# One-hot tiles on VectorE, experts' weight banks emptied by ScalarE, waits moved to the banks that need them

## The chip, the cores and the metric

The kernel runs on one core of a Trainium2 chip, in one launch. The metric is the device time of one execution in microseconds (us). Engines: PE is TensorE, PEld its weight loads, DVE is VectorE, ACT is ScalarE, POOL is GpSimd, SP is SyncE. Each has its own queue of instructions, executed in order, and waits on semaphores for the others.

## What is computed

For x of 8 x 256 x 128, all in float32: a layer norm, then an attention block with a layer norm of its own (16 heads of 64, two null keys and values per head, l2-normalized queries and keys, ALiBi slopes, causal) and a mixture of experts (8 experts of width 256, the best two per token, one shared expert), both added to x.

```python
xn = _layernorm(x)
x = x + attn(xn, ...) + ffn(xn, ...)
# ffn, routed part
probs = sigmoid(xt @ router_w.T + routing_bias)
topk_p, topk_idx = top_k(probs, 2);  topk_p /= sum(topk_p)
w = zeros((T, E)).at[arange(T)[:, None], topk_idx].add(topk_p)
h = silu(einsum('th,eih->tei', xt, wg)) * einsum('th,eih->tei', xt, wu)
routed = einsum('te,teh->th', w, einsum('tei,ehi->teh', h, wd))
```

## The kernel before

The program has four stages on the same core. The order of each engine's instructions is written out by hand, engine by engine; semaphores tie them together.

**Setup and routing.** The 2048 tokens are 16 tiles of 128. Both layer norms are made (xn1, xn2), written to DRAM (norm_x) and turned by PE through banks 4 and 5 (`tokens_turned(0)` to `(11)`, L1019; ScalarE empties them in `turned_out`, L572). The logits are on PE, and a long chain of small VectorE instructions finds the best two experts of each token, and the slot of each of the 4096 pairs in a list sorted by expert, which has 39 tiles of 128 slots (`slot`, L821). The list must be inverted, to know the token of each slot (`tok`). For this a slot number is split into a tile (hi) and a place (lo). Thirty-two one-hot tiles of the place, `sl_lo`, are multiplied on PE with `sl_val` (L1065), and VectorE adds and casts the result (L847, L848). VectorE makes the first sixteen of the one-hot tiles (L835), POOL the other sixteen (L436, semaphore lo_b). Then VectorE makes `tile_expert`, the expert of each tile (L837 to L840).

**Weights.** Fourteen groups of weights are transposed by PE into banks 0 to 3 (`transpose_group`, L1002; group n goes to bank n % 4 and waits until group n - 4 was emptied): 0 to 7 are gate and up of an expert each, 8 to 11 the down projections of two experts each, 12 and 13 those of the shared expert. `split_group` empties the banks: of 0 to 7 the even ones on ScalarE (L562), all others on VectorE (L756, L759), group 12 on both, as a high and a low part. Groups 0 to 3 (EARLY) stand before `tokens_turned(8)`, the rest behind the inversion. ScalarE rounds the attention's weights to a high part (L596, L597), VectorE takes the difference as their low part wq_lo and wkv_lo (L859, L860), ahead of `split_group(4)`. The norm of the null keys is worked out by VectorE right behind `tok` (L849 to L855), POOL (`nr`, L438) and VectorE again (L865).

**Products ahead and experts.** After that comes a part of the first batch's attention, `entry("ahead")` on each engine: eight products of queries and keys (L998 to L1000), their squares and copies on ScalarE, row norms on VectorE, powers and scaling on POOL. Then `nulls()`, eight matmuls of PE (L1078) whose result goes through ScalarE to VectorE (`unull`, L869). Then the experts' loop over the 39 tiles: gather (`gather`, an indirect DMA issued by POOL, ring of RX = 8, L443), transpose (L1213), gate and up (L1228), gate on ScalarE and VectorE, transpose (L1220), down (L1239), store by SP (L357). These are five steps apart in a software pipeline; ScalarE empties each PSUM bank. POOL's queue is: `nr`, gathers 0 to 7, norms and scaling of products 0 to 3, then product 4 to 7 each with four gathers behind it, then the 15 other gathers. PE enters the loop only after waits for both side banks, `slots_ready` and `un_ready`, and loads the first tile's expert number into a register.

**Batches.** Eight batches of attention, shared expert and sum, in which PE, VectorE and ScalarE are nearly always busy. POOL gathers the experts' results there, four indirect DMAs in each batch (L520).

Of the kernel before, what the change touches and what calls it, by code (L numbers as in the profile page):

```python
# [10 lines left out]
ALU = mybir.AluOpType  # L11
ACT = mybir.ActivationFunctionType
AX = mybir.AxisListType
# [6 lines left out]
E, I, TOPK = 8, 256, 2  # L20
# [7 lines left out]
SIM_SCALE = 8.0  # L28
# [13 lines left out]
def build(nc, a, out):  # L42


    with ExitStack() as ctx:
# [110 lines left out]
        def three_d(n, m):  # L156
# [48 lines left out]
            "chain", "slots_ready", "digits", "hi_ready", "lo_a", "lo_b", "inv_ps", "tok_ready", "xn_out", "w_ps", "w_hi", "w_lo", "w_act", "wraw_hi", "wraw_lo",  # L205
# [59 lines left out]
        def count(part, i, until=HEADS):  # L265

            return sum(1 for job in part_jobs(part, i) if job[0] < until)
# [38 lines left out]
        def head_at(part, s, lag):  # L306
# [7 lines left out]
                   [egu[:, e, :]], "gu" if e % 2 else "act") for e in range(E)]  # L314
        groups += [([raw_d[:, e, c * P:(c + 1) * P] for e in (e2, e2 + 1) for c in range(2)],
                    [ed[:, e2:e2 + 2, :].rearrange("p e n -> p (e n)")], "d") for e2 in range(0, E, 2)]
# [55 lines left out]
        def _(pool):  # L372
# [61 lines left out]
            pool.wait_ge(g.digits, 1)  # L434
            for n in range(flat // 2, flat):
                gp.tensor_scalar(sl_lo[:, n, :], iota_l[:], lo_f[:, n:n + 1], None, ALU.is_equal).then_inc(g.lo_b, 1)  # L436
# [303 lines left out]
        def _(dve):  # L740
# [3 lines left out]
            def link(ins):  # L744
                chain[0] += 1
                ins.then_inc(g.chain, 1)
                dve.wait_ge(g.chain, chain[0])
# [28 lines left out]

            dve.wait_ge(g.rstd_ready, 2)
            dve.wait_ge(g.lg_ps, 4)
            dve.wait_ge(g.small_in, 16 * 8)
# [54 lines left out]
            for n in range(flat // 2):  # L834
                ve.tensor_scalar(sl_lo[:, n, :], iota_l[:], lo_f[:, n:n + 1], None, ALU.is_equal).then_inc(g.lo_a, 1)  # L835
# [8 lines left out]
            for n in range(EARLY):  # L844
                split_group(n)
            dve.wait_ge(g.inv_ps, 1)
            link(ve.reduce_sum(tok_f[:], bank[7][:, 0:2 * SLOT_TILES].rearrange("p (k n) -> p n k", k=2), AX.X))  # L847
            ve.tensor_copy(tok[:], tok_f[:]).then_inc(g.tok_ready, 1)  # L848
            link(ve.tensor_tensor(nsq[:], nraw[:, 0, :], nraw[:, 0, :], ALU.mult))  # L849
            link(ve.reduce_sum(nss[:], nsq[:], AX.X))  # L850
            ve.tensor_scalar(nsm[:], nss[:], L2_EPS2, None, ALU.max).then_inc(g.n_sm, 1)
            link(ve.tensor_scalar(kdim[:], qsc[:], SIM_SCALE, None, ALU.mult))
            ve.tensor_tensor(kdim[:], kdim[:], ksc[:], ALU.mult).then_inc(g.kdim_ready, 1)
            ve.tensor_copy(nv2[:, 0, :], nraw[:, 1, :]).then_inc(g.n2_ready, 1)
            ve.tensor_copy(nv2[:, 1, :], nraw[:, 1, :]).then_inc(g.n2_ready, 1)  # L855
            dve.wait_ge(g.xhi, 2)
            ve.tensor_tensor(xs2[0][1], xn2T[:, 0:SEQ], xs2[0][0].bitcast(F32), ALU.subtract).then_inc(g.xlo, 1)
            dve.wait_ge(g.wraw_hi, 2)
            ve.tensor_tensor(wq[1][:], raw_w[:, 0:INNER], wq[0][:].bitcast(F32), ALU.subtract).then_inc(g.wraw_lo, 1)  # L859
            ve.tensor_tensor(wkv[1][:], raw_w[:, INNER:3 * INNER], wkv[0][:].bitcast(F32), ALU.subtract).then_inc(g.wraw_lo, 1)  # L860
            for n in range(EARLY, len(groups)):
                split_group(n)
            dve.wait_ge(g.n_r, 1)
            for i in range(2):
                ve.tensor_scalar(nk2[:, i, :], nraw[:, 0, :], nr[:, 0:1], None, ALU.mult).then_inc(g.n2_ready, 1)  # L865
# [127 lines left out]
        def _(pe):  # L993
# [66 lines left out]
            pe.wait_ge(g.rw_ev, 1)  # L1060
            pe.wait_ge(g.hi_ready, 2)
            for k, made in enumerate((g.lo_a, g.lo_b)):
                pe.wait_ge(made, flat // 2)
                for n in range(k * flat // 2, (k + 1) * flat // 2):
                    ins = te.matmul(bank[7][:, 0:2 * SLOT_TILES], sl_lo[:, n, :], sl_val[:, n, :, :].rearrange("p k n -> p (k n)"),  # L1065
                                    start=n == 0, stop=n == flat - 1)
            ins.then_inc(g.inv_ps, 1)
            for n in range(EARLY, len(groups)):
                transpose_group(n)
# [14 lines left out]
            pe.wait_ge(g.wraw_lo, 2)  # L1084
# [4 lines left out]
            def side_job(job, b):  # L1089
                kind, c, w, t, i, n = job  # L1090
                nb = b + 1
                tt = slice(t * P, (t + 1) * P)


                if n > 0:
                    pe.wait_ge(left[i], n)
                if kind == "kq":
                    pe.wait_ge(g.xlo, 2 if isinstance(b, int) and b < 0 else 2 * nb + 2 - w)
                    ins = three(side[i][:], [x[:, tt] for x in (xs2 if w else xs1)[nb % 2]],
                                [x[:, c * 512:(c + 1) * 512] for x in (wq if w else wkv)], True, True)  # L1100
                if kind == "tr":
                    src = (qtok if w else ktok)[t]
                    pe.wait_ge(g.kqn, 8 * (b if c else nb) + nth(c, w, t) + 1)
                    for q in range(4):
                        p = 4 * c + q
                        ins = te.transpose(side[i][:, q * P:(q + 1) * P], src[:, p * P:(p + 1) * P], ident[:])  # L1106
                if kind == "v":
                    pe.wait_ge(g.xlo, 2 * (b if c else nb) + 2)
                    ins = three(side[i][:], [x[:, tt] for x in xs1[(b if c else nb) % 2]],
                                [x[:, INNER + c * 512:INNER + (c + 1) * 512] for x in wkv], True, True)  # L1110
                if kind == "sh":
                    pe.wait_ge(g.xlo, 2 * b + 2)
# [77 lines left out]

            pe.wait_ge(g.tok_ready, 1)
# [4 lines left out]
            for i in range(2):  # L1196
                if count("ahead", i):
                    pe.wait_ge(left[i], count("ahead", i))
            pe.wait_ge(g.slots_ready, 2)
            pe.wait_ge(g.un_ready, 1)  # L1200

            def expert_of(n):
                return pe.value_load(tile_expert[0:1, bass.ds(n, 1)], min_val=0, max_val=E - 1)

            def experts():
                e_of = {0: expert_of(0)}
                for st in range(SLOT_TILES + 5):
# [7 lines left out]
                    if n is not None:  # L1215
                        pe.wait_ge(g.m_h, n + 1)
                        if n >= 2:
                            pe.wait_ge(g.m_hT, n - 1)
                        for c in range(2):
                            ins = te.transpose(bank[4 + n % 2][:, c * P:(c + 1) * P], mh[n % RH][:, c * P:(c + 1) * P], ident[:])  # L1220
                        ins.then_inc(g.m_hps, 1)
# [10 lines left out]
                    if n is not None:  # L1232
                        pe.wait_ge(g.m_hT, n + 1)
                        if n >= 2:
                            pe.wait_ge(g.m_yev, n - 1)
                        w = ed[:, bass.ds(e_of[n], 1), :].rearrange("p o n -> p (o n)")
# [39 lines left out]
```

## Time and profile before

| | |
|---|---|
| three runs | 476.31, 474.17, 476.16 us; median 476.16 |
| the profiled execution | 477.23 us, its span 475.2 us |
| busy | PE 421.2 us (89%), DVE 355.0 (75%), ACT 347.3 (73%), POOL 323.9 (68%) |
| setup, routing, weights | 0 to 57.5 us |
| products ahead | 57.5 to 70.3 us |
| experts' loop | 70.3 to about 150 us |
| eight batches | about 150 to 475 us |
| granted TensorE clock, mean | 0.96 |

A row of a timeline has start, duration, engine, line, operation, output <- inputs, shape, count, and in brackets the idle time before it and what ended it. The chain of waits goes back from the last instruction to what released it; a piece of it is work, or a wait. "Issue" is time in which an engine waited for nothing that the profile shows. The small inputs' DMAs were all issued by 6.8 us, the weights' by 16 us.

### The profile page before, as it was taken

How to read it: one execution, taken by the hardware profiler on the slowest of the kernel's cores; microseconds unless marked ns; L12 is line 12 of the kernel's file. 1: busy time of each engine (PE TensorE's matmuls, PEld its weight loads, DVE VectorE, ACT ScalarE, POOL GpSimd, SP SyncE). 2: the span in 40 equal slices, each digit the busy share in tenths (PEclk: the TensorE clock that was granted, in tenths of full speed). 3: DMA queues.
4: the chain of work that ended last, by engine and by line, in shares of the span. 5: the costliest groups of instructions: out<-in, count | busy, mean ns of one | idle time of the engine just before them, and what ended most of it. 6: DMA issues, size and time to landing. Idle time of an engine off the chain costs nothing.

```text
span 475.2 us, 10668 instructions
## 1 busy us (share of the span) xinstructions
PE 421.2 (89%) x2946; PEld 320.0 (67%) x2946; DVE 355.0 (75%) x1385; ACT 347.3 (73%) x1053; POOL 323.9 (68%) x488
## 2 busy tenths in 40 slices
PE   3853679995998799999999999999999999999986
PEld 3753546653666577777777777777777677777764
DVE  5695754442452788898988889889898988989694
ACT  3460275643666778998997998899799899989774
POOL 4797898874501577878877877887887777786400
PEclk9995798996999989999999999999999999999999
DMA  7930101222321000001001001000100100100100
GB/s 211 350 95 1 30 15 40 72 69 57 68 50 51 1 18 8 2 20 27 1 2 45 2 3 34 13 1 11 38 0 2 46 1 1 30 19 2 45 2 12
DMA packets 21368, 17.75 MB, mean 37 GB/s; under 512 B 2984, under 2 KB 18896, under 8 KB 21184
## 3 DMA queue, kind: packets, MB, share of 16 engines
q1 hardware_dynamic: 18224, 12.39, 8.8%
q0 software_dynamic: 2272, 4.66, 4.4%
q8 instruction: 26, 0.43, 0.4%
q14 instruction: 30, 0.25, 0.2%
q10 hardware_dynamic: 816, 0.03, 0.1%
HBM read 12.41 MB, written 4.65 MB: 36 GB/s over the span
## 4 chain that ended last, share of the span: by engine, by line
PE 65%; DVE 13%; ACT 7%; POOL 5%; issue 5%; another core or an unknown queue 3%; DMA 2%; DVEq 0%; SPq 0%; ACTq 0%; POOLq 0%
PE bank L1158 8%; PE bank L1146 7%; PE bank L1228 7%; PE bank L1106 6%; PE bank L1136 6%; PE bank L998 5%; PE bank L1000 5%; PE bank L999 4%; PE bank L1181 4%; PE bank L1239 3%; DVE arena_b L927 3%; POOL arena_a L436 3%; PE bank L1137 3%; DVE arena_b L912 2%
## 5 line engine op out<-in xcount | busy, mean ns | idle before, releaser
L691 ACT ACTIVATE arena_b<-arena_b,nmx 128x130 f32<-128x130 f32 (+1 forms) x256 | 115.2, 461 | 8.5 <-DVE nmx L912 7.6
L912 DVE CUSTOM_DVE_ANT_0 arena_b<-bank,bias 128x130 f32<-128x130 f32 (+1 forms) x256 | 81.6, 356 | 19.6 <-PE bank L1158 10.3
L927 DVE TENSOR_SCALAR arena_b<-arena_b,rden 128x130 f32<-128x130 f32 (+1 forms) x256 | 81.4, 366 | 4.5
L469 POOL TENSOR_TENSOR arena_b<-arena_b,rnorm 128x512 f32<-128x512 f32 x64 | 66.8, 1044 | 19.8 <-DVE arena_b L927 13.5
L456 POOL TENSOR_TENSOR rpow<-ssm,mhalf 128x8 f32<-128x8 f32 x32 | 52.5, 1641 | 26.5 <-DVE ssm L900 26.4
L1146 PE MATMUL bank<-ident,arena_b 128*128 128x128 f32 x384 | 65.4, 280 | 4.7 <-DVE arena_b L927 4.1
L1158 PE MATMUL bank<-arena_a 64*128 64x130 f32 (+1 forms) x512 | 60.2, 354 | 0.9 <-ACT arena_a L656 0.8
L453 POOL TENSOR_TENSOR rnorm<-ssm,mhalf 128x8 f32<-128x8 f32 x32 | 53.4, 1669 | 8.3 <-DVE ssm L900 8.1
L1146 PEld LDWEIGHTS bank<-ident,arena_b 128*128 128x128 f32 x384 | 44.2, 141 | 20.4 <-DVE arena_b L927 10.7
L443 POOL DMA_INDIRECT arena_b<-norm_x,tok x39 | 40.8, 1046 | 18.6 <-PE bank L1213 9.9
L691 ACT ACTIVATION_READ_ACCUMULATOR arena_b<-arena_b,nmx 128x1 f32 x256 | 51.8, 202 | 0.0
L973 DVE SCALAR_TENSOR_TENSOR arena_b<-arena_b,bank 128x256 f32<-128x256 f32 x39 | 16.4, 422 | 44.0 <-ACT arena_b L725 33.1
L633 ACT ACTIVATE arena_b<-bank 128x512 f32<-128x512 f32 x64 | 38.1, 595 | 12.6 <-PE bank L1000 11.6
L896 DVE TENSOR_REDUCE ssq<-arena_b 128x8 f32<-128x512 f32 x64 | 43.5, 679 | 4.5 <-ACT arena_b L633 3.5
L1106 PE MATMUL bank<-ident,arena_b 128*128 128x128 f32 x256 | 38.9, 280 | 7.9 <-ACT arena_a L646 7.4
L1228 PE MATMUL bank<-egu,mxT 128*128 x78 | 42.9, 634 | 0.0
L1158 PEld LDWEIGHTS bank<-arena_a 64*128 64x128 f32 x512 | 34.0, 188 | 12.6 <-issue 6.5
L1106 PEld LDWEIGHTS bank<-ident,arena_b 128*128 128x128 f32 x256 | 28.2, 141 | 20.6 <-ACT arena_a L646 11.4
L942 DVE COPY probT<-bank 128x384 f32<-128x384 f32 x64 | 35.3, 552 | 8.9 <-PE bank L1146 4.4
L1136 PE MATMUL bank<-probT,arena_a 128*64 128x256 f32 x256 | 42.0, 397 | 0.0
L1239 PEld LDWEIGHTS bank<-ed,mhT 128*128 128x128 f32 x156 | 23.6, 198 | 24.2 <-issue 23.9
L506 POOL COPY pnull<-arena_b 128x4 f32<-128x4 f32 x128 | 22.4, 208 | 24.6 <-DVE arena_b L927 24.5
(207 smaller groups left out, 1003.1 us busy)
## 6 DMA issues: line engine op xcount, KB each, us to landing
slot_y<-arena_b SPq DMA_DIRECT2D x39, 64.0 KB
arena_a<-in_L_attn_x_dram SPq DMA_DIRECT2D x2, 512.0 KB, 5.4
arena_b<-in_L_ffn_wd_dram SPq DMA_DIRECT2D x1, 1024.0 KB, 9.6
arena_b<-in_L_attn_Wkv_dram SPq DMA_DIRECT2D x1, 1024.0 KB, 8.4
norm_x<-arena_a SPq DMA_DIRECT2D x1, 1024.0 KB, 8.9
arena_b<-in_L_attn_x_dram SPq DMA_DIRECT2D x8, 128.0 KB
out_dram<-arena_b SPq DMA_DIRECT2D x8, 128.0 KB
arena_b<-norm_x,tok POOLq DMA_INDIRECT x39
```

Of the source, the lines that this page charges most:

```text
L453: gp.tensor_tensor(rnorm[:, j, :], ssm[:, j, :], mhalf[:, 0:HEADS // 2], ALU.pow).then_inc(g.r_ready, 1)
L456: gp.tensor_tensor(rpow[:, j, :], ssm[:, j, :], mhalf[:, 0:HEADS // 2], ALU.pow).then_inc(g.pw, 1)
L469: gp.tensor_tensor(rows, rows, bc(rnorm[:, j, :], DH), ALU.mult).then_inc(g.kqn, 1)
L691: sc.activation(prob[:, (HEADS * b + h) % RP, c], sim[h % 2][:, c], ACT.Exp, scale=-1.0, bias=nmx[:, h % HEADS, t:t + 1], accum_out=den[:, ...
L896: ve.reduce_sum(ssq[j % 2][:], sqb[j % 2].rearrange("p (h d) -> p h d", d=DH), AX.X).then_inc(g.red, 1)
L912: ve.tensor_tensor_reduce(out=sim[h % 2][:, c], in0=bank[h % 2][:, c], in1=bias[:, c], scale=-SLOPES[h], scalar=3e38, op0=ALU.add, op1=ALU ...
L927: ve.tensor_scalar(pr, pr, rden[:, h % HEADS, t:t + 1], None, ALU.mult).then_inc(g.pn, 1)
L1106: ins = te.transpose(side[i][:, q * P:(q + 1) * P], src[:, p * P:(p + 1) * P], ident[:])
L1136: te.matmul(ofour[r, o:o + SEQ], v[:, 0, hh * DH:(hh + 1) * DH], pT[:, 0:SEQ], start=True, stop=False)
L1146: ins = te.transpose(bank[2 + h % 2][:, k * P:(k + 1) * P], prob[:, (HEADS * b + h) % RP, c:c + P], ident[:])
L1158: ins = te.matmul(bank[half][:, c0:c1], qT[r, h // 2, q0:q0 + P], kT[r, h // 2, 0:c1 - c0], start=True, stop=True)
L1228: te.matmul(bank[2 + n % 2][:], mxT[n % RH][:], w, start=True, stop=True).then_inc(g.m_gups, 1)
```

## The change

There are five edits. (1) VectorE makes all 32 one-hot tiles, and PE waits for them in eights; POOL makes none. (2) The null rows' norm, its copies and kdim stand before the logits on VectorE, nk2 right before `tok`. (3) ScalarE empties all groups 0 to 11; VectorE keeps its parts of 12 and 13. (4) PE transposes groups 4 to 7 before the inversion, and on VectorE wq_lo and wkv_lo stand behind the groups; PE waits for each at the first product that reads it. (5) The waits in front of the experts' loop stand at the instructions that write the banks in question or read unull, and the first expert number is loaded before the products.

```diff
         groups = [([raw_gu[:, w, 2 * e + c, :] for w in range(2) for c in range(2)],
-                   [egu[:, e, :]], "gu" if e % 2 else "act") for e in range(E)]
+                   [egu[:, e, :]], "act") for e in range(E)]
         groups += [([raw_d[:, e, c * P:(c + 1) * P] for e in (e2, e2 + 1) for c in range(2)],
-                    [ed[:, e2:e2 + 2, :].rearrange("p e n -> p (e n)")], "d") for e2 in range(0, E, 2)]
+                    [ed[:, e2:e2 + 2, :].rearrange("p e n -> p (e n)")], "act") for e2 in range(0, E, 2)]
...
-            pool.wait_ge(g.digits, 1)
-            for n in range(flat // 2, flat):
-                gp.tensor_scalar(sl_lo[:, n, :], iota_l[:], lo_f[:, n:n + 1], None, ALU.is_equal).then_inc(g.lo_b, 1)
             pool.wait_ge(g.n_sm, 1)
...
+            dve.wait_ge(g.small_in, 16 * 8)
+            link(ve.tensor_tensor(nsq[:], nraw[:, 0, :], nraw[:, 0, :], ALU.mult))
+            link(ve.reduce_sum(nss[:], nsq[:], AX.X))
+            ve.tensor_scalar(nsm[:], nss[:], L2_EPS2, None, ALU.max).then_inc(g.n_sm, 1)
+            link(ve.tensor_scalar(kdim[:], qsc[:], SIM_SCALE, None, ALU.mult))
+            ve.tensor_tensor(kdim[:], kdim[:], ksc[:], ALU.mult).then_inc(g.kdim_ready, 1)
+            ve.tensor_copy(nv2[:, 0, :], nraw[:, 1, :]).then_inc(g.n2_ready, 1)
+            ve.tensor_copy(nv2[:, 1, :], nraw[:, 1, :]).then_inc(g.n2_ready, 1)
             dve.wait_ge(g.rstd_ready, 2)
             dve.wait_ge(g.lg_ps, 4)
-            dve.wait_ge(g.small_in, 16 * 8)
...
-            for n in range(flat // 2):
-                ve.tensor_scalar(sl_lo[:, n, :], iota_l[:], lo_f[:, n:n + 1], None, ALU.is_equal).then_inc(g.lo_a, 1)
+            for n in range(flat):
+                ve.tensor_scalar(sl_lo[:, n, :], iota_l[:], lo_f[:, n:n + 1], None, ALU.is_equal).then_inc(g.lo_ready, 1)
...
             for n in range(EARLY):
                 split_group(n)
+            dve.wait_ge(g.n_r, 1)
+            for i in range(2):
+                ve.tensor_scalar(nk2[:, i, :], nraw[:, 0, :], nr[:, 0:1], None, ALU.mult).then_inc(g.n2_ready, 1)
             dve.wait_ge(g.inv_ps, 1)
...
             dve.wait_ge(g.xhi, 2)
             ve.tensor_tensor(xs2[0][1], xn2T[:, 0:SEQ], xs2[0][0].bitcast(F32), ALU.subtract).then_inc(g.xlo, 1)
+            for n in range(EARLY, len(groups)):
+                split_group(n)
             dve.wait_ge(g.wraw_hi, 2)
...
-            for n in range(EARLY, len(groups)):
-                split_group(n)
-            dve.wait_ge(g.n_r, 1)
...
-            pe.wait_ge(g.rw_ev, 1)
+            for n in range(EARLY, E):
+                transpose_group(n)
             pe.wait_ge(g.hi_ready, 2)
...
+            for n in range(flat):
+                if n % 8 == 0:
+                    pe.wait_ge(g.lo_ready, n + 8)
...
-            for n in range(EARLY, len(groups)):
+            for n in range(E, len(groups)):
                 transpose_group(n)
...
-            pe.wait_ge(g.wraw_lo, 2)
...
                 if kind == "kq":
+                    if isinstance(b, int) and b < 0:
+                        pe.wait_ge(g.wraw_lo, 2 - w)
...
+            pe.wait_ge(g.slots_ready, 2)
+            e_of = {0: expert_of(0)}
             pe.wait_ge(g.tok_ready, 1)
             entry("ahead", -1, range(AHEAD))
             nulls()
...
-            for i in range(2):
-                if count("ahead", i):
-                    pe.wait_ge(left[i], count("ahead", i))
-            pe.wait_ge(g.slots_ready, 2)
-            pe.wait_ge(g.un_ready, 1)
...
+                        if n == 1:
+                            pe.wait_ge(left[0], count("ahead", 0))
...
+                        if n == 0:
+                            pe.wait_ge(g.un_ready, 1)
+                        if n == 1:
+                            pe.wait_ge(left[1], count("ahead", 1))
```

## Rows read from the trace of the kernel before

**Rows 1.** The page's first line.

```profile
span 475.2 us, 10668 instructions
```

**Rows 2.** Busy us (instructions) by stage: PE, PEld, DVE, ACT, POOL; granted clock, DMA share, GB/s.

```profile
70.30:103.00 32.70, 31.82 (x153) 20.14 (x153) 14.92 (x36) 19.12 (x70) 27.93 (x27) 0.95 0.22 58
103.00:114.00 11.00, 5.58 (x25) 3.20 (x23) 1.07 (x3) 2.00 (x7) 6.62 (x7) 0.80 0.26 61
...
150.00:475.00 325.00, 307.82 (x2383) 237.72 (x2381) 275.27 (x1152) 276.23 (x848) 225.86 (x344) 0.99 0.06 15
```

**Rows 3.** Timeline, logits to token list: DVE, POOL and PE.

```profile
18.93 0.29 DVE L781 TENSOR_TENSOR lgs<-bank,rstd 128x128 f32<-128x128 f32 x1 [3.40 <-PE bank L1030]
...
31.64 12.90 POOL L436 TENSOR_SCALAR arena_a<-iota_l,lo_f 128x128 bf16<-128x128 bf16 x16
...
34.82 2.91 DVE L835 TENSOR_SCALAR arena_a<-iota_l,lo_f 128x128 bf16<-128x128 bf16 x16
...
39.01 0.42 DVE L843 TENSOR_TENSOR arena_r<-xn1T,arena_r 128x256 fp32r<-128x256 f32 x1
...
44.59 1.22 PE L1065 MATMUL bank<-sl_val,arena_a 128*128 128x78 bf16 x16 [5.52 <-POOL arena_a L436]
...
46.13 0.18 DVE L848 CAST tok<-tok_f 128x39 int32<-128x39 f32 x1
```

**Rows 4.** Timeline, token list to first product.

```profile
46.93 0.57 POOL L438 TENSOR_TENSOR nr<-nsm,mhalf 32x1 f32<-32x1 f32 x1 [2.39 <-DVE nsm L851]
...
47.59 1.21 DVE L859 TENSOR_TENSOR wq_lo<-arena_b,wq_hi 128x1024 fp32r<-128x1024 f32 x1
47.73 4.37 POOL L443 DMA_INDIRECT arena_b<-norm_x,tok  x1 [0.23 <-issue]
...
48.72 2.27 DVE L860 TENSOR_TENSOR wkv_lo<-arena_b,wkv_hi 128x2048 fp32r<-128x2048 f32 x1
...
51.65 3.76 PE L1012 MATMUL bank<-ident,arena_b 128*128 128x128 f32 x18 [2.46 <-DVE egu L756]
...
52.40 0.95 POOL L443 DMA_INDIRECT arena_b<-norm_x,tok  x1 [0.30 <-issue]
...
57.48 0.50 PE L998 MATMUL bank<-wq_hi,arena_r 128*128 128x512 f32 x1
```

**Rows 5.** Timeline, null matmuls and experts' loop; 102.18 is tile 20, 99.31 gather 20.

```profile
66.45 1.94 PE L1078 MATMUL bank<-wo,probT 128*32 128x128 f32 x16
...
70.31 0.43 PE L1213 MATMUL bank<-ident,arena_b 128*128 128x128 f32 x2 [1.92 <-DVE unull L869]
...
99.31 1.04 POOL L443 DMA_INDIRECT arena_b<-norm_x,tok  x1 [0.17 <-issue]
...
102.18 0.27 PE L1213 MATMUL bank<-ident,arena_b 128*128 128x128 f32 x1
...
114.04 0.95 POOL L443 DMA_INDIRECT arena_b<-norm_x,tok  x1 [2.43 <-PE bank L1213]
```

**Rows 6.** Chain of waits in order of time: start, us, what.

```profile
103.68 1.40 another core or an unknown queue
...
111.60 2.09 another core or an unknown queue
...
449.94 1.39 another core or an unknown queue
```

**Rows 7.** Instructions of a line: ns min/median/max, first and last start.

```profile
L562 ACT ACTIVATE egu<-bank x4: 597/598/598, 26.3 to 48.4; 128x512 f32<-128x512 f32 x4
...
L756 DVE COPY egu<-bank x4: 669/678/686, 39.3 to 51.5; 128x512 f32<-128x512 f32 x4
...
L520 POOL DMA_INDIRECT arena_b<-slot_y,slot_now x16: 943/947/1075, 173.0 to 416.8; - x16
```

**Rows 8.** DMA transfers from 50 to 55 us, in 40 slices.

```profile
GB/s 0 0 0 0 0 0 0 0 0 0 0 0 0 0 0 0 0 0 0 0 0 0 197 229 98 0 0 0 0 0 0 0 197 197 66 66 0 0 0 0
```

**Rows 9.** POOL busy (instructions) of its one-hot line alone, in one stretch.

```profile
31.60:34.80 3.20, 3.16 (x2) 0.94 0.00 0
```

More of the change, by code:

```diff
@@ L204, in build @@
             "t_ps", "t_ev", "rw_ps", "rw_ev", "lg_ps", "lg_ready", "lth_ready", "ohs_ready", "rank_ps",
-            "chain", "slots_ready", "digits", "hi_ready", "lo_a", "lo_b", "inv_ps", "tok_ready", "xn_out", "w_ps", "w_hi", "w_lo", "w_act", "wraw_hi", "wraw_lo",
+            "chain", "slots_ready", "digits", "hi_ready", "lo_ready", "inv_ps", "tok_ready", "xn_out", "w_ps", "w_hi", "w_lo", "w_act", "wraw_hi", "wraw_lo",
             "n_sm", "n_r", "n2_ready", "n_ps", "nvT_ready", "u_ps", "un_hi", "un_ready", "kdim_ready", "kt_null",
@@ L848, in _ @@
             ve.tensor_copy(tok[:], tok_f[:]).then_inc(g.tok_ready, 1)
[L849 to L855, printed above, removed]
             dve.wait_ge(g.xhi, 2)
             ve.tensor_tensor(xs2[0][1], xn2T[:, 0:SEQ], xs2[0][0].bitcast(F32), ALU.subtract).then_inc(g.xlo, 1)
+            for n in range(EARLY, len(groups)):
+                split_group(n)
             dve.wait_ge(g.wraw_hi, 2)
@@ L860, in _ @@
             ve.tensor_tensor(wkv[1][:], raw_w[:, INNER:3 * INNER], wkv[0][:].bitcast(F32), ALU.subtract).then_inc(g.wraw_lo, 1)
-            for n in range(EARLY, len(groups)):
-                split_group(n)
-            dve.wait_ge(g.n_r, 1)
-            for i in range(2):
-                ve.tensor_scalar(nk2[:, i, :], nraw[:, 0, :], nr[:, 0:1], None, ALU.mult).then_inc(g.n2_ready, 1)
             def nulls():
@@ L1059, in _ @@
                 tokens_turned(i)
-            pe.wait_ge(g.rw_ev, 1)
+            for n in range(EARLY, E):
+                transpose_group(n)
             pe.wait_ge(g.hi_ready, 2)
[L1062 to L1066, printed above, removed]
+            for n in range(flat):
+                if n % 8 == 0:
+                    pe.wait_ge(g.lo_ready, n + 8)
+                ins = te.matmul(bank[7][:, 0:2 * SLOT_TILES], sl_lo[:, n, :], sl_val[:, n, :, :].rearrange("p k n -> p (k n)"),
+                                start=n == 0, stop=n == flat - 1)
             ins.then_inc(g.inv_ps, 1)
-            for n in range(EARLY, len(groups)):
+            for n in range(E, len(groups)):
                 transpose_group(n)
@@ L1189, in entry, with expert_of @@
                             side_job(job, b)
+            def expert_of(n):
+                return pe.value_load(tile_expert[0:1, bass.ds(n, 1)], min_val=0, max_val=E - 1)
+            pe.wait_ge(g.slots_ready, 2)
+            e_of = {0: expert_of(0)}
             pe.wait_ge(g.tok_ready, 1)
@@ L1193, in _ @@
             nulls()
-            for i in range(2):
-                if count("ahead", i):
-                    pe.wait_ge(left[i], count("ahead", i))
-            pe.wait_ge(g.slots_ready, 2)
-            pe.wait_ge(g.un_ready, 1)
-            def expert_of(n):
-                return pe.value_load(tile_expert[0:1, bass.ds(n, 1)], min_val=0, max_val=E - 1)
             def experts():
-                e_of = {0: expert_of(0)}
                 for st in range(SLOT_TILES + 5):
```

## The prediction, made before the changed kernel was run

> **What bounds the kernel now.** I read the page's span first, then the busy time by stage, then the chain of waits in order of time, and last the timelines of the stages that the change touches. The span is 475.2 us [rows 1]; the profiled execution took 477.23 us, so 2.0 us lie around it, and it stands 1.07 us above the median of 476.16. The eight batches (from 150 us on) are 325 us long, and PE is busy for 307.82 of them [rows 2]. None of their work is touched. The change lies in the first 70 us and at the entry of the experts' loop. So it can gain only by bringing the end of that loop forward.
>
> The chain tells three things. From 31.64 to 44.54 POOL makes sixteen one-hot tiles, and PE's second half of the inversion (L1065) starts only at 44.59, when they are done [rows 3]. Then come weight transposes and splits, and the first query/key product starts at 57.48 [rows 4]. The loop's first transposes start at 70.31 [rows 5]. In the loop PE is busy for 31.82 of 32.70 us up to 103, but in the next 11 us for only 5.58 [rows 2]: ACT issues an instruction only every two microseconds or so there, released by nothing that the profile can name. The chain has five such pieces in a row, 103.68 to 113.69, 9.8 us in all, and four more of 1.06 to 1.78 us (5.8 us together) in the batches, the last at 449.94 [rows 6].
>
> **Part 1, the one-hot tiles.** VectorE made its sixteen from 34.82 to 37.73, 0.182 us apiece, and what follows it (tile_expert and the low part of xs1) ends at 39.43, that is 1.70 us later [rows 3]. Thirty-two take 5.82 us and end at 34.82 + 5.82 = 40.64; with the 1.70 the engine is at 42.34. The two nk2 scalings come next, as small as the cast of tok, 0.18 [rows 3], so at the most 0.4 together: 42.75. PE's 32 small matmuls are pulled along in eights: sixteen took 1.22 [rows 3], so the last eight need 0.6 after 40.64 and end at 41.3. They are hidden behind the 1.70. From the end of the last of these matmuls, 45.81, to the end of the cast of tok, 46.31, lie 0.5 with the reduction, so tok is ready at 42.75 + 0.5 = 43.2, **3.1 us earlier**. VectorE is late last, not PE. For tiles that cost more with POOL away there is no reason, and for cheaper ones there is one: POOL read SBUF meanwhile. Bounds are 0.5 us less and 0.2 us more.
>
> **Part 2, the null rows' norm moved forward.** The seven VectorE operations of it ran between tok and 47.3, about 1.1 us. Now they stand in VectorE's idle 3.40 us before the logits (up to 18.93) [rows 3], behind the wait for the small inputs, which comes forward with them. Queued behind are the logits and all of the routing; cover 3.4, cost 1.1, so nothing. If the inputs were not there by 15.5, every us of that wait beyond 2.3 would go straight to tok. POOL's pow for them (46.93 to 47.50) stood between tok and the first gather at 47.73 [rows 4]; it now runs at 31.7, when POOL is idle. So the gathers start 0.2 us after tok, at 43.4: **4.3 us earlier** (47.73 - 43.4). Eight gathers in a row, then norm work, then four gathers after each norm: POOL waits for nothing in that sequence except its own issue gaps, so gather 20, which was issued at 99.31 [rows 5], comes at 95.0.
>
> **Part 3, banks emptied by ScalarE, and the order of splits.** PE now transposes groups 4 to 7 ahead of the inversion, into banks that ScalarE has emptied. ScalarE pays two more copies ahead of the turned tokens (0.60 each [rows 7]), partly in its idle time: it is later by 0.6 to 1.2, I take 1.0, and so is PE, whose last turned tokens then end at about 35. Groups 4 to 7 are 16 transposes of 0.21 (3.76 for 18, [rows 4]) and end at about 38.4, still 2.2 before VectorE's last tile, which covers them. After the inversion groups 8 to 13 follow, 22 transposes: 18 took 3.76 us [rows 4], so 4.5, until 45.8. ScalarE keeps pace: 0.60 a group against PE's 0.85. VectorE's part of groups 12 and 13 ends 1.3 us later at 47.1. Then wq_lo (1.21) must come before the first product, which starts at 48.3, and wkv_lo (until 50.4) before the third. **That is 9.2 us earlier** than 57.48. The first expert register load, moved ahead of this, costs about 1 us on PE's queue and lies beside wq_lo.
>
> The row for who is better at emptying: ScalarE's copy of 128x512 takes 598 ns at the median, VectorE's 678 [rows 7]. The Trainium skill speaks against the move ("Trainium Architecture — The Big Picture", The five engines, in one table): VectorE is up to about three times faster per element at simple arithmetic. By it eight groups would lose 0.4 us each; by the rows they win 0.08 each. The trace does not agree for this shape and PSUM source, and neither price is on the path except that of group 12.
>
> **Part 4, waits at their banks.** The product stage is shifted as it is, 48.3 + (66.45 - 57.48) = 57.3, then the null matmuls, 1.94 us [rows 5], until 59.3. Up to now PE then stood until 70.31, 1.92 us behind VectorE's unull [rows 5]. That wait now stands at the first down projection, five steps on, and is hidden there. The loop could start at 59.4, **10.9 us earlier**.
>
> **What is late next.** The gathers, which came forward by only 4.3. Data of a gather move about 1.1 us after its instruction ends: the first ended at 52.10 and its bytes moved in the 23rd to 25th of the 40 slices from 50 to 55 us, so at 52.75 to 53.1 [rows 4, 8]. Gather 20 landed so at 99.31 + 1.04 + 1.1 = 101.45; tile 20 was transposed at 102.18 [rows 5], 0.7 later. After the change PE could reach tile 20 at 102.18 - 10.9 = 91.3, but the gather lands at 97.15. PE waits for it, and the gain at tile 20 is 102.18 - 97.15 = **5.0 us**. Tiles 8, 12 and 16 wait in the same way. From tile 20 on gathers come every 1.25 us, faster than PE takes them. 5.9 us of the earlier start are thus worth nothing, and the same 5.9 are a cushion: the product stage may slip by them at no cost.
>
> Does ScalarE's stop of 9.8 us remain? It began 4.4 us into a row of gathers issued back to back from 99.31 on, and ended at 113.69, when POOL had stood for 2.43 us because its ring of eight was full [rows 5, 6]. The pieces in the batches also begin some 4 us after the first gather there (L520, sixteen into one buffer from 173.0 on) [rows 7]. The row of gathers stays, longer if anything, so I keep the stop at its price and allow 0.8 more, since PE follows the gathers more closely when it begins.
>
> **The sum.** 477.23 - 5.0 = 472.2 for the profiled execution; against the median 476.16 - 5.0 = **471.2**. Own range of this case 469.3 to 473.0.
>
> **A rule on the shared port.** POOL got only two of its tiles done in the 3.20 us in which VectorE ran L829 and L831, and the first gather took 4.37 us against 0.95 for the second, while VectorE ran L859 and L860 from 47.59 to 50.99 [rows 4, 9]: 3.3 us too much, which is their overlap. The Trainium skill has this ("SBUF — State Buffer", Who interferes with whom): a VectorE instruction with two SBUF inputs and a GpSimd one that reads SBUF exclude each other, and the second to issue waits. By that rule, the trace agrees, and the 3.3 us are merely met by a later gather. If they were instead a price of the first gather, and the rule held as well, the next rival follows.
>
> **Rivals.** (a) *The stop vanishes.* It hangs on how ScalarE's stream, with some sixteen more instructions and waits in front, meets the gathers. Against it: the same row of gathers. Price 9.8: 471.2 - 9.8 = 461.4. (b) *Gathers pay twice.* The first keeps its 4.37 and wq_lo and wkv_lo hold up a later one for 3.3 more: POOL comes 1.0 earlier, tile 20 1.7, time 474.5. For it: nothing shows a first gather without VectorE beside it. (c) *ScalarE stops in the first row too.* Eight gathers, 43.4 to 56.5, now lie over its products' work. A stop from 47.8 to 58 uses up the cushion and delays the first norm; gain about 0.5: 475.7. Against it: in the row from 47.73 on ScalarE showed no such stop. (d) *Slower.* The change moves ScalarE's stream against the gathers in the batches as well, where it lost 5.8 us in four of eight. With 1.78 in each of the eight it loses 14.2, 8.4 more: 479.6. It decides from 4.9 us more on, that is from four more stops of the usual size; below that it only eats the gain. (e) *The change doesn't do what it says*, because VectorE's tiles slow down or PE's wait for groups holds the inversion: 476.
>
> **How the numbers follow.** Forecast 0.55, (a) 0.21, (b) 0.09, (c) 0.05, (d) 0.07, (e) 0.03. For 8 in 10 the range takes in forecast, (a) with half a microsecond to spare, and (b): 460.8 to 474.8. A change of 0.5% (2.4 us, about what a measurement of this kernel can tell from none) divides at 473.8 and 478.5. Faster: forecast and (a) with a little of (b), 0.78; slower: (d), 0.07; the rest 0.15.
>
> **What the profile after would show.** Part 1: tok cast ending near 43.2, no POOL tile. Part 2: first gather near 43.4, about 1 us long, with a later one stretched; if the first is long too, (b). Part 3: first product near 48.3. Part 4: first expert transpose near 59.4 and no gap behind unull. What is late next: PE waiting for gathers at tiles 8, 12, 16 and 20, and tile 20 near 97.2. The stop: ScalarE pieces without a named releaser in the late row; without them (a). The batches should last 325 us; 330 or more would be (d). The forecast falls if tile 20 comes before 96 or after 99, or if the stop is gone.

## The result, and the profile after

The changed kernel takes 468.69 us (median of 10; 467.59 to 471.08), the one before 476.04 (median of 10). The ratio is 0.9857, with a 95% interval from 0.9831 to 0.9883: **1.4% faster, 7.35 us**. The forecast was 471.2 us, 5.0 us less than before. The profiled execution took 469.34 us, its span is 467.2 us, 8.0 less than in [rows 1].

First the timeline of the changed kernel from the one-hot tiles to the first product. It answers to [rows 3, 4].

```profile
35.36 5.29 DVE L839 TENSOR_SCALAR arena_a<-iota_l,lo_f 128x128 bf16<-128x128 bf16 x32
...
40.70 0.47 PE L1063 MATMUL bank<-sl_val,arena_a 128*128 128x78 bf16 x8 [0.83 <-DVE arena_a L839]
...
41.01 2.59 PE L1009 MATMUL bank<-ident,arena_b 128*128 128x128 f32 x22
...
42.81 0.19 DVE L855 CAST tok<-tok_f 128x39 int32<-128x39 f32 x1
...
43.31 1.22 POOL L440 DMA_INDIRECT arena_b<-norm_x,tok  x1 [11.36 <-DVE tok L855]
...
45.20 1.22 DVE L861 TENSOR_TENSOR wq_lo<-arena_b,wq_hi 128x1024 fp32r<-128x1024 f32 x1
46.08 1.16 POOL L440 DMA_INDIRECT arena_b<-norm_x,tok  x1 [0.30 <-issue]
46.33 2.29 DVE L862 TENSOR_TENSOR wkv_lo<-arena_b,wkv_hi 128x2048 fp32r<-128x2048 f32 x1
...
46.52 0.77 PE L995 MATMUL bank<-wq_hi,arena_r 128*128 128x512 f32 x1 [2.68 <-DVE wq_lo L861]
...
47.54 1.89 POOL L440 DMA_INDIRECT arena_b<-norm_x,tok  x1 [0.30 <-issue]
```

tok is there at 43.0 instead of 46.3, the first gather is issued at 43.31 instead of 47.73 and lasts 1.22 us instead of 4.37, and the first product starts at 46.52 instead of 57.48. Two later gathers are long too: the one at 46.08 meets the seam between wq_lo and wkv_lo, the one at 47.54 runs beside wkv_lo.

Then the entry of the loop and tile 20, which answer to [rows 5]; the first column is the start in us.

```profile
56.45 1.93 PE L1076 MATMUL bank<-wo,probT 128*32 128x128 f32 x16
58.31 0.44 PE L1207 MATMUL bank<-ident,arena_b 128*128 128x128 f32 x2
...
92.85 1.04 POOL L440 DMA_INDIRECT arena_b<-norm_x,tok  x1 [0.17 <-issue]
...
95.85 0.33 PE L1207 MATMUL bank<-ident,arena_b 128*128 128x128 f32 x1 [1.15 <-DMA arena_b<-norm_x,tok]
...
134.74 0.27 PE L1207 MATMUL bank<-ident,arena_b 128*128 128x128 f32 x1
```

The loop starts 12.0 us earlier, with no gap behind the null matmuls. Tile 20 is only 6.3 us earlier (95.85 against 102.18), and PE now waits for the transfer in front of it. The last row is tile 38, 7.0 us earlier than in the kernel before, where its row is this:

```profile
141.78 0.27 PE L1213 MATMUL bank<-ident,arena_b 128*128 128x128 f32 x1
```

The chain of waits in order of time shows the same hand-over from the gathers to PE, and then the stop of ScalarE (start, us, what).

```profile
69.17 2.63 DMA arena_b<-norm_x,tok
...
92.85 2.96 DMA arena_b<-norm_x,tok
...
99.03 4.62 another core or an unknown queue
...
104.12 3.16 another core or an unknown queue
...
107.33 1.36 another core or an unknown queue
...
210.42 1.09 another core or an unknown queue
```

The three pieces of the stop are 9.1 us together, against 9.8 in [rows 6]. In the batches there are three pieces, 5.7 us together; the first of them is the last line above. The busy time of the batches' stage, which answers to the last of [rows 2]:

```profile
142.00:467.00 325.00, 307.14 (x2387) 237.01 (x2385) 275.62 (x1152) 276.30 (x849) 226.43 (x344) 1.00 0.06 15
```

The window of 325 us was chosen as long as that of [rows 2]; PE is as full in it as before (307.14 against 307.82 us). From tile 38 to the end of the span it is 332.5 us, against 333.4 before.

### The profile page after: what moved, and what is told of

The parts are those of the page before. It is cut to its first block, busy times and chain, and to the rows that moved or that the text cites. A ratio compares the mean times of both kernels' runs of the same rounds, so it can differ in the third digit from the quotient of the medians.

```text
span 467.2 us, 10670 instructions
## 1 busy us (share of the span) xinstructions
PE 417.5 (89%) x2946; PEld 316.9 (68%) x2946; DVE 355.4 (76%) x1393; ACT 352.0 (75%) x1061; POOL 309.5 (66%) x472
## 4 chain that ended last, share of the span: by engine, by line
PE 58%; DVE 15%; POOL 8%; ACT 7%; issue 6%; another core or an unknown queue 3%; ACTq 1%; DMA 1%; DVEq 0%; POOLq 0%
PE bank L1157 7%; PE bank L1145 7%; PE bank L1105 6%; PE bank L1135 5%; PE bank L995 5%; PE bank L997 4%; PE bank L1180 4%; PE bank L996 4%; PE bank L1224 4%; POOL arena_b L440 3%; DVE arena_b L924 3%; DVE arena_b L909 3%; ACT arena_b L688 2%; PE bank L1136 2%
## 5 line engine op out<-in xcount | busy, mean ns | idle before, releaser
L440 POOL DMA_INDIRECT arena_b<-norm_x,tok x39 | 38.7, 993 | 29.2 <-DVE tok L855 11.4
L630 ACT ACTIVATE arena_b<-bank 128x512 f32<-128x512 f32 x64 | 38.1, 595 | 14.4 <-PE bank L997 14.1
L893 DVE TENSOR_REDUCE ssq<-arena_b 128x8 f32<-128x512 f32 x64 | 43.4, 678 | 2.1 <-ACT arena_b L630 1.6
L1105 PEld LDWEIGHTS bank<-ident,arena_b 128*128 128x128 f32 x256 | 28.2, 141 | 21.1 <-ACT arena_a L643 11.8
```

Source lines behind the costliest of these rows:

```text
L440: pool.indirect_dma_start(mx_in[n % RX], None, xn_dram, bass.IndirectOffsetOnAxis(ap=tok[:, n:n + 1], axis=0)).then_inc(m_in[n % RX], 16)
```

## The experiments

In what follows, "stretch" is the time from tile 20 to tile 38, in which 18 tiles at 1.63 us would take 29.4: 39.6 before, 38.9 after. So 10.2 and 9.5 us are lost in it. Medians and ratios are against the kernel before, run beside each group of experiments (475.69, 476.13 and 475.58 us; 476.04 beside the changed kernel). A difference to the changed kernel crosses two such groups and is uncertain by some 0.5 us more.

### Which part brings the time

**Edits 1 and 2 alone.** On the kernel before:

```diff
-            pool.wait_ge(g.digits, 1)
-            for n in range(flat // 2, flat):
-                gp.tensor_scalar(sl_lo[:, n, :], iota_l[:], lo_f[:, n:n + 1], None, ALU.is_equal).then_inc(g.lo_b, 1)
...
-            for n in range(flat // 2):
-                ve.tensor_scalar(sl_lo[:, n, :], iota_l[:], lo_f[:, n:n + 1], None, ALU.is_equal).then_inc(g.lo_a, 1)
+            for n in range(flat):
+                ve.tensor_scalar(sl_lo[:, n, :], iota_l[:], lo_f[:, n:n + 1], None, ALU.is_equal).then_inc(g.lo_ready, 1)
```

and the null rows' norm moved as in the change.

> The kernel before with edits 1 and 2 alone: all one-hot tiles on VectorE, the null rows' norm ahead of the logits, POOL free of both. Theory (the end moves with the gathers): VectorE still copies groups 1 and 3 ahead of tok (1.3 us), so tok is ready at about 44.3, the first gather is issued at 44.5 instead of 47.7, and it is still about 4 us long, since wq_lo and wkv_lo stand right behind tok on VectorE. Gather 20 comes 3.2 us earlier and so does the end: 472.8. Rival (the whole gain comes from the one-hot tiles): 468.7, as with all five edits.

Measured 469.04 us, ratio 0.9864 (0.9825 to 0.9903), 6.65 us faster: the rival's number, and within the intervals the whole gain. The theory's 472.8 was 3.8 us too high. The trace says why, here around the first gathers.

```profile
43.78 0.18 DVE L855 CAST tok<-tok_f 128x39 int32<-128x39 f32 x1
...
44.21 1.22 DVE L859 TENSOR_TENSOR wq_lo<-arena_b,wq_hi 128x1024 fp32r<-128x1024 f32 x1
44.27 2.25 POOL L440 DMA_INDIRECT arena_b<-norm_x,tok  x1 [10.39 <-DVE tok L855]
45.35 2.28 DVE L860 TENSOR_TENSOR wkv_lo<-arena_b,wkv_hi 128x2048 fp32r<-128x2048 f32 x1
46.82 1.63 POOL L440 DMA_INDIRECT arena_b<-norm_x,tok  x1 [0.30 <-issue]
...
48.76 0.95 POOL L440 DMA_INDIRECT arena_b<-norm_x,tok  x1 [0.30 <-issue]
```

tok and the first gather come nearly as expected (43.96, 44.27). But the gather was through at the seam between wq_lo and wkv_lo, instead of waiting for both as before; only the second met wkv_lo. The row of eight is 11.7 us long instead of 13.1, gather 20 comes at 94.42 (4.9 earlier, 3.2 expected), tile 20 at 97.57. The product stage starts at 53.32 and the loop at 65.62, 7.3 us later than in the changed kernel, but tile 20 is only 1.7 and tile 38 only 1.8 us later, and the median 0.35. So edits 3 to 5 bring nothing that these runs can tell from none.

**Edit 5 undone** in the changed kernel: the waits stand in front of the loop again.

```diff
+            for i in range(2):
+                if count("ahead", i):
+                    pe.wait_ge(left[i], count("ahead", i))
+            pe.wait_ge(g.un_ready, 1)
+
             def experts():
                 for st in range(SLOT_TILES + 5):
```

> The changed kernel with edit 5 undone: PE waits for both side banks and for unull in front of the experts' loop again. Theory (PE waits for gather 8, so an earlier entry is worth nothing): the loop starts 1 to 2 us later, at 59.5 to 60.3 instead of 58.3, gather 8, gather 20 and the end stay, within 0.5 us of the changed kernel, 468.7. Rival (the entry of the loop sets the end): 1.2 to 1.9 us slower, 470.3.

Measured 467.54 us, ratio 0.9845 (0.9812 to 0.9877), the same as the changed kernel (0.9857) within the intervals. The stretch is 37.7 us, 1.2 shorter than in the changed kernel, though nothing of POOL's order differs: the stop varies by that much. The loop starts at 59.03 although tok was 0.7 us earlier in that execution (42.33). Edit 5 saves PE 1.4 us, measured from tok, and brings nothing.

**Edit 3 undone** in the changed kernel: VectorE empties the odd groups and 8 to 11 again.

```diff
-                   [egu[:, e, :]], "act") for e in range(E)]
+                   [egu[:, e, :]], "gu" if e % 2 else "act") for e in range(E)]
...
-                    [ed[:, e2:e2 + 2, :].rearrange("p e n -> p (e n)")], "act") for e2 in range(0, E, 2)]
+                    [ed[:, e2:e2 + 2, :].rearrange("p e n -> p (e n)")], "d") for e2 in range(0, E, 2)]
```

> The changed kernel with edit 3 undone: VectorE empties groups 1, 3, 5, 7 and 8 to 11 again, the orders stay as changed. Theory: PE's group 5 must wait for group 1, which VectorE copies only behind the one-hot tiles (42.4 to 43.7), so the inversion starts near 45.5 and takes 2.4 us, tok is ready near 48.5, 5.5 us later than in the changed kernel, and all gathers with it; end 468.7 + 5 = 473.7 or a little later. Rival (the tiles alone count, not who empties the banks): 468.7 to 469.5.

Measured 472.89 us, ratio 0.9942 (0.9922 to 0.9962), near the theory's 473.7. Its timeline:

```profile
41.73 1.28 DVE L753 COPY egu<-bank 128x512 f32<-128x512 f32 x2
42.47 2.82 PE L1009 MATMUL bank<-ident,arena_b 128*128 128x128 f32 x12 [8.44 <-DVE egu L753]
...
45.08 2.29 PE L1063 MATMUL bank<-sl_val,arena_a 128*128 128x78 bf16 x32
...
47.68 0.18 DVE L855 CAST tok<-tok_f 128x39 int32<-128x39 f32 x1
```

PE stood 8.44 us for a bank, and the inversion came behind it; tok was ready at 47.86, 4.9 us later than in the changed kernel. So with groups 4 to 7 ahead of the inversion (edit 4), ScalarE must have the banks (edit 3); the one without the other gives back 4.2 of the 7.35 us.

**Edit 3 alone** on the kernel before, the same two lines the other way round.

> The kernel before with edit 3 alone: ScalarE empties groups 0 to 11, nothing else is moved. Theory: tok waits for POOL's tiles at 44.5 as before, the first gather is issued at 47.7 as before, the product stage comes some 4 us earlier and gains nothing since the gathers are late: 475.5 to 476, no change. Rival (the entry of the loop sets the end): 472.

Measured 473.9 us, ratio 0.997 (0.9949 to 0.9991): 1.8 us faster, more than expected but not the 4 of the rival. The loop starts 4.2 us earlier (66.12), gather 20 at 98.96 only 0.35 and tile 20 at 101.80 only 0.4 earlier. Most of the rest came in the stretch, 38.5 instead of 39.6, so from a smaller stop. The waits put back in front changed it by as much, so this run does not show that it belongs to the edit.

### The gather and VectorE

**wkv_lo made four times**, on the changed kernel:

```diff
-            ve.tensor_tensor(wkv[1][:], raw_w[:, INNER:3 * INNER], wkv[0][:].bitcast(F32), ALU.subtract).then_inc(g.wraw_lo, 1)
+            for i in range(4):
+                ins = ve.tensor_tensor(wkv[1][:], raw_w[:, INNER:3 * INNER], wkv[0][:].bitcast(F32), ALU.subtract)
+                if i < 3:
+                    link(ins)
+            ins.then_inc(g.wraw_lo, 1)
```

> The changed kernel with the subtraction that makes wkv_lo (2.3 us, both inputs in SBUF) done four times in a row on VectorE, with the same result, beside gathers 2 to 7. Theory (VectorE with two SBUF inputs keeps POOL from its gather until an instruction of VectorE ends): one gather gets through for each of the four, so 46.3 to 55.5 holds four gathers instead of seven, the row of eight is 3 to 5 us longer, gather 20 and the end are later by as much: 472 to 474. Rival (no exclusion, the 1.9 us of gather 3 had another reason): gathers of 0.95 us beside it, end unchanged within 1 us, since the products' slip of 6.9 is mostly hidden.

Measured 471.8 us, ratio 0.9927 (0.989 to 0.9964), 3.1 more than the changed kernel and just below the theory's 472 to 474. Timeline of VectorE and POOL:

```profile
45.58 9.27 DVE L863 TENSOR_TENSOR wkv_lo<-arena_b,wkv_hi 128x2048 fp32r<-128x2048 f32 x4
...
46.78 1.89 POOL L440 DMA_INDIRECT arena_b<-norm_x,tok  x1 [0.30 <-issue]
48.98 2.03 POOL L440 DMA_INDIRECT arena_b<-norm_x,tok  x1 [0.30 <-issue]
51.31 2.02 POOL L440 DMA_INDIRECT arena_b<-norm_x,tok  x1 [0.30 <-issue]
53.63 2.03 POOL L440 DMA_INDIRECT arena_b<-norm_x,tok  x1 [0.30 <-issue]
55.97 0.95 POOL L440 DMA_INDIRECT arena_b<-norm_x,tok  x1 [0.30 <-issue]
```

The gathers fall into step with VectorE, one per instruction of 2.3 us, and are back at 0.95 when it ends. The row of eight takes 14.4 us instead of 11.1, as the theory had it; the rival (gathers of 0.95) is out. The loop starts 6.3 us later (64.61), tile 20 only 2.1 (97.96), as gather 20 does (2.4).

### ScalarE's stop

**ScalarE's stream shifted** by 64 instructions, on the changed kernel:

```diff
             for n in range(EARLY, len(groups)):
                 split_group(n)
+                if n == 7:
+                    for _ in range(64):
+                        act.sem_inc(g.passed, 1)
```

> The changed kernel with 64 increments of a semaphore that nobody waits for, on ScalarE between groups 7 and 8, where it is idle. Nothing of POOL's is moved. If the stop belongs to a place in ScalarE's stream (a block of instructions that comes in late), it moves forward by 64 instructions, about five tiles, to tile 16 or so, or changes its size by several us. If it belongs to the gathers it stays: first late ScalarE instruction 5 to 7 us after gather 20 is issued, 8 to 10 us in all, end 468 to 470.

Measured 467.07 us, ratio 0.9819 (0.9787 to 0.9851). Gather 20 is issued at 92.32 and the stop stays behind it; from the chain:

```profile
99.47 2.83 another core or an unknown queue
```

This is the first of four pieces, 8.3 us together, and the stretch is 38.7. So the stop begins 7.2 us behind gather 20, where it was 6.2 in the changed kernel, and did not move forward by five tiles: it follows the gathers, not a place in ScalarE's stream.

The pauses have a step of their own. In the kernel before, ScalarE's instructions that end a pause start at 105.09, 107.99, 108.70, 111.57 and 113.70, here at 102.32, 104.42, 106.55 and 107.96: all these distances (0.71 to 2.90 us) are within 0.06 of a multiple of 0.71; the gathers come every 1.25. Where that step comes from, no run shows.

**Late gathers with a pause**, on the changed kernel, by two small POOL copies ahead of each:

```diff
             for n in range(RX + 4 * (len(ahead) - 4), SLOT_TILES):
+                for i in range(2):
+                    gp.tensor_copy(pad[:, (2 * n + i) * 4:(2 * n + i) * 4 + 4], mhalf[:, 0:4])
                 gather(n)
```

> The changed kernel with two small POOL copies ahead of each of gathers 24 to 38, so that these follow each other at about 1.7 us instead of 1.25. Theory (the stop comes from the unbroken row): ScalarE stops for less than 3 us or not at all, PE then waits a little for each late gather, tile 38 at about 125 instead of 134.7, end near 459. Rival (the stop is bound to ScalarE's stream or to the stores): the stop stays, end 468 to 469.

Measured 465.81 us, ratio 0.9794 (0.9763 to 0.9826), 2.9 less than the changed kernel and 7 more than expected. The gathers came every 1.45 us, not 1.7, and the stretch is 36.4, 2.5 us less than in the changed kernel but only 1.3 less than in the run with the waits in front. The stop shrank and stayed; the expected 3 us or less was wrong.

**Gathers spread among the norms**, on the changed kernel:

```diff
+            at_n = RX
             for k in range(len(ahead)):
                 norms(*ahead[k][1:])
                 scale_by_norm(*ahead[k][1:])
-                if k >= 4:
-                    for n in range(RX + 4 * (k - 4), RX + 4 * (k - 3)):
-                        gather(n)
-            for n in range(RX + 4 * (len(ahead) - 4), SLOT_TILES):
-                gather(n)
+                for _ in range((0, 5, 5, 5, 4, 4, 4, 4)[k]):
+                    gather(at_n)
+                    at_n += 1
```

> The changed kernel with another order in POOL's queue: after gathers 0 to 7 come the norms of two products, then five, five, five, four, four, four and four gathers, each followed by the norms of one more product but the last. Theory (two limits behind one another: gather 8 comes after four norms, and ScalarE stops for 8 to 10 us in the long unbroken row of late gathers): gather 8 is issued near 60.5 instead of 69.2, PE waits for no gather, no row is longer than five, so the stop is gone; tile 38 is transposed at 67.0 + 31 x 1.63 = 117.5 instead of 134.7, and the end is near 451.5. Rival (the stop belongs to a place in ScalarE's own stream and not to the gathers): the stop stays with 8 to 9 us, 460.

Measured **457.46 us**, ratio 0.9606 (0.9564 to 0.9648): 18.7 us faster than before, 11.2 faster than the change. The windows' row of the loop's stage (columns as in [rows 2]):

```profile
57.00:123.00 66.00, 61.37 (x313) 39.03 (x314) 29.85 (x72) 38.72 (x145) 50.29 (x49) 1.00 0.30 64
```

and tile 38 in its timeline:

```profile
122.72 0.27 PE L1206 MATMUL bank<-ident,arena_b 128*128 128x128 f32 x1
```

PE is busy for 93% of the loop at a granted clock of 1.00; in the changed kernel it was 64.60 of 77 us at 0.93 (58 to 135 us). Tile 38 is 12.0 us earlier than in the changed kernel: 5.1 are there at tile 20 already (90.74), since the loop starts 1.4 earlier in this run, gather 8 comes at 60.88 instead of 69.17, and PE waits for no gather any more. The other 6.9 come in the stretch, which is 32.0. No piece without a releaser is left in the loop's chain.

It missed the expected 451.5. Not for the gathers: every tile from 8 on is transposed at least 5.1 us after its gather started, and where PE did wait for one, in all the runs, it went on after 2.6 to 3.4, once 4.4. A short form of the stop is left. Once in each row of gathers ScalarE comes late, and then runs up to eight instructions in a burst (77.16 to 78.59), and the tiles slip. From tile 8 (67.15) to 38, 30 tiles at 1.63 would take 49.0 us; they took 55.6.

**Longer rows, norms behind them.** The same with other counts, (0, 5, 5, 5, 5, 5, 6, 0) and (0, 6, 6, 6, 6, 7, 0, 0):

```diff
-                for _ in range((0, 5, 5, 5, 4, 4, 4, 4)[k]):
+                for _ in range((0, 6, 6, 6, 6, 7, 0, 0)[k]):
```

> As e4, but with five gathers after each of five norms, six after the next and the last norm behind all gathers. In e4 POOL's own work (31 gathers of 1.25 us, six norms of 2.9) held the gathers back and tile 38 came at 122.7 instead of 117.5. Theory: 2.9 us less before the last gather, tile 38 near 120.5, end 2 to 3 us below e4's 457.5. Rival (a row of five or six is long enough for ScalarE's stop): pieces of 1 to 3 us return in the loop, end 457 to 460.

> As e4, but with six gathers after each of four norms, seven after the next and two norms behind all gathers. Theory by POOL's work alone: 5.8 us less, PE is the bound with 1.63 us a tile, tile 38 near 118, end near 453. If ScalarE's stop begins 5 to 7 us after a row begins, as in the changed kernel, rows of six and seven (7.5 and 8.8 us) bring it back in parts: end 455 to 460.

Measured 460.0 (0.9683; 0.9643 to 0.9723) and 459.83 us (0.9689; 0.9647 to 0.9731), both slower than 457.46, though their intervals touch that of the spread order. Tile 38 came at 125.6 and 124.8. With rows of six the pieces are back; from the chain of that kernel:

```profile
67.31 1.38 another core or an unknown queue
...
76.86 2.10 another core or an unknown queue
...
97.42 2.08 another core or an unknown queue
```

They begin about 7.2, 6.4 and 5.0 us after the row's first gather (60.14, 70.44 and 92.41). With rows of five the chain names none in the loop, but the pauses are there, under PE's name:

```profile
74.39 0.61 PE L1238 MATMUL bank<-ed,mhT 128*128 x4
...
76.08 0.28 ACT L703 ACTIVATE arena_b<-bank 128x128 f32<-128x128 f32 x1 [1.09 <-PE bank L1238]
...
77.60 0.27 PE L1206 MATMUL bank<-ident,arena_b 128*128 128x128 f32 x1
```

The matmuls ended at 75.00, and ScalarE read their result only at 76.08; the tile at 77.60 comes 2.76 us behind the one before it. In an undisturbed tile it reads it 0.04 us after their end. The last gather came at 113.20 instead of 115.76, as the theory wanted, and the tiles slipped all the same. Over the four runs with spread gathers, the tiles slip by 0.3 to 0.8 us for each row of four, 0.6 to 1.9 for five and 1.7 to 2.5 for six: 6.6 us from tile 8 to 38 in the spread order, 8.9 and 9.3 in these two. That is most of why they are slower.

**The spread on the kernel before**, without the five edits.

> The kernel before with the gathers' order of e4 and nothing else. Theory (the stop belongs to the unbroken row, whatever the change did ahead of it): no stop; tiles go on at 1.63 us from tile 7 (79.3 before), tile 38 at 130 to 133 instead of 141.8, end 464 to 467. Rival (the gain of e4 needs the five edits): 474 to 476.

Measured 469.6 us, ratio 0.9887 (0.9854 to 0.992), above the theory's 464 to 467. The stretch is 31.6, so the long stop is gone here too, but tile 38 comes only late:

```profile
134.51 0.27 PE L1212 MATMUL bank<-ident,arena_b 128*128 128x128 f32 x1
```

The gathers don't hold the loop back: every tile from 8 on starts at least 8.7 us after its gather. The loop starts late, at 69.24. From its start to tile 38 it takes 65.3 us, and with the five edits 65.8 (56.88 to 122.72). So in the spread order the entry of the loop sets the end, which it did not in the old order: the entry is 12.4 us earlier with the five edits, tile 38 is 11.8, and the median 12.1. The order saves 6.0 us on the kernel before and 11.2 on the changed one.

## Why the prediction was right, and where it was not

- *Bound, and stages left alone*: right. Behind tile 38 the program kept its length within 0.9 us.
- *Part 1, tok 3.1 us earlier, at 43.2*: right, 43.0. The row of tiles took 5.29 us where 5.82 stood, but began 0.5 later. VectorE, not PE, was last: the last eight matmuls ended at 41.2, beside it.
- *Part 2, first gather at 43.4*: right, 43.31.
- *"POOL waits for nothing in that sequence", gather 20 at 95.0*: **this step failed.** It came at 92.85. The prediction kept the row of eight at its 13.1 us, with the 3.3 us beside wq_lo and wkv_lo "merely met by a later gather". They were not met whole. A gather that arrives in the middle of wkv_lo waits only for the rest of it, and one that arrives beside wq_lo can pass at the seam, as with edits 1 and 2 alone; in the kernel before it did not, though it began as soon behind wq_lo's start (0.14 against 0.06 us), and no run shows why. The gathers at 46.08 and 47.54 took 1.15 us too much together; with the first, which ended before wq_lo began and was 0.27 too long all the same, that is 1.4 us, so the row took 11.1 us. The runs with wkv_lo fourfold and with edits 1 and 2 alone show both. The rule of the Trainium skill that was quoted ("SBUF — State Buffer", Who interferes with whom) holds here, as the steps of 2.03 us in the fourfold run show. The error was in taking the price of one encounter for that of another.
- *Part 3, first product at 48.3*: off by 1.8 (46.52), as the 22 transposes took 2.59 us instead of 4.5. The 4.5 was taken from 18 transposes in 3.76 us, in which the granted clock was 0.58 (51.65 to 55.5 in the kernel before); here it is 0.97 (41 to 46 us). The products paid some of it back: from the first product to the null matmuls 9.9 us went by instead of 9.0, at 0.50 up to 52.4 and 0.99 behind it (0.81 before). Neither touched the forecast, since both lie in the cushion.
- *Part 4, entry at 59.4*: 58.31, nothing behind unull. Worth nothing: right, by the run with the waits put back and by the fourfold one, in which the entry was 6.3 us later and tile 20 only 2.1, less than its gather (2.4). That holds for this order of the gathers alone; spread, they leave the entry to set the end.
- *What is late next: the gathers; tile 20 at 97.15*: the mechanism is right, PE waits for them at tiles 8, 16 and 20. The term was mis-sized. The prediction took the end of the bytes' transfer for the moment at which PE goes on, 2.14 us after the gather's start; on the chain the wait ends after 2.96 (2.63 at tile 8). By 2.96, gather 20 of the kernel before was usable at 102.3, when PE took it (102.18, the profile's times being that rough), so of the 0.7 us of slack hardly any existed. Tile 20 gained nearly what gather 20 gained, 6.3 and 6.5 us.
- *The stop stays*: right, 9.1 us in three pieces against 9.8, stretch 38.9 against 39.6. That it belongs to the unbroken row of gathers was argued from its place; the shifted stream and the spread order now support it.
- *Sum*: 471.2 forecast, 468.69 measured, 2.5 off and below the case's own range (469.3 to 473.0). Only the wide range, which was stretched for the vanished stop, takes it in. By its own sign (tile 20 before 96) the forecast also falls, by 0.15 us. At tile 20 it was 1.3 off, and that is small partly by luck: gather 20 came 2.15 us earlier than forecast, and its data could be used 0.8 us later after its start. The rest is a slightly smaller stop (0.7) and what lies around the loop.
- *Rivals*: the stop did not vanish; gathers did not pay twice, the first took 1.22 us; ScalarE did not stop in the first row; in the batches it lost 5.7 us against 5.8.

What ScalarE waits for in the stop stays open. No run shows its cause, only that it begins 4 to 7 us into a row of indirect DMAs, goes on for about 2 us after the last gather ahead of POOL's pause (106.39 and 108.71 in the changed kernel), shrinks a little with pauses of 0.2 us, and comes down to a slip of 0.3 to 1.9 us a row when a norm of 2.9 us stands after every four or five. Stores run beside all of these rows; whether they take part, no run tried.

## What to carry to other kernels

When an entry is brought forward, look for what feeds the loop from another queue: here 12 us at PE became 6.3, because the gathers on POOL's queue came forward by 6.5. Once the feeding queue is put in order, ask again: with the gathers spread, the same entry sets the end. A wait row in the middle of a loop that no engine explains deserves an experiment of its own; the order of POOL's queue brought another 11 us, more than the change itself, 6.9 of 12.0 at tile 38 from the shorter stop and the rest from PE's waits for gathers. And a wait that is named after PE may be ScalarE's own: compare the end of the instruction named with the start of the one that waited. The price of a collision, last, is that of one encounter: it depends on where in the other instruction it falls and on whether it gets in at a seam, so it moves when either side is moved.

## What the runs showed of the hardware

- Indirect DMAs issued back to back on POOL beside the loop's stores hold ScalarE up, which issues four instructions a tile here. In the nine runs with the late row in one piece, 8.3 to 10.2 us are lost between tiles 20 and 38, 7.0 with the pauses. With rows of four the tiles slip by 0.3 to 0.8 us a row, of five by 0.6 to 1.9, of six by 1.7 to 2.5. The first row of eight, with no stores beside it, showed no stop.
- In the long stop ScalarE's pauses end in steps of 0.71 us.
- A gather of 0.95 us beside a VectorE subtraction with both inputs in SBUF takes until that instruction ends, plus about 0.8 (2.03 each in step with 2.3); beside two of them in a row it took 4.37 us in the kernel before, 2.25 with edits 1 and 2 alone and 1.16 in the changed one. Where it began accounts for the last; why one passed at the seam between the two and the other did not stays open.
- An indirect gather of 64 KB is usable by PE 1.92 us after its instruction ends (92.85 + 1.04 to 95.81). Over the waits of all runs PE went on 2.6 to 3.4 us after the gather's start, once 4.4.
- For 128x512 from PSUM ScalarE's copy took 598 ns, VectorE's 678.
